# Blocks 12 and 13 mixed side by side by DMA, other margins in the plan, and a double pass taken out, in a fused Mamba, MLP and stream-mixing kernel

## The edit

A second pass of `rms_out(1, 1)` over the same tile is taken out, and the low part of `w_out` is computed inside the first tile's body instead of before it. The plan leaves more room between the stream products of TensorE and their copies. Blocks 12 and 13 get result and product buffers of their own; all eight of their products are made in turn, and both blocks' sums are done by accumulating DMAs, each block waiting only for its own. Block 13's adds leave VectorE. The products of block 15 are planned as soon as its mixers are ready, ahead of block 14's mixing.

```diff
                     for _ in dt:
                         pass
-                    rms_out(1, 1)
...
-                    dve.wait_ge(wo_hi, 1)
-                    v.scalar_tensor_tensor(wout_lo[:, :, :].rearrange("p h d -> p (h d)"), ...
+                    def wout_low():
+                        dve.wait_ge(wo_hi, 1)
+                        v.scalar_tensor_tensor(wout_lo[:, :, :].rearrange("p h d -> p (h d)"), ...
...
                         decay_scores(m, q, 0)
+                        if isinstance(m, int) and m == 0:
+                            wout_low()
...
             def prod_of(b, n):
-                return up_raw[:, n, :] if b in LATE and n >= 2 else prod[:, (shared.index(b) * 4 + n) % 2, :]
+                if b in PAIR:
+                    i = 2 * n + b - PAIR[0]
+                    return up_raw[:, 7 + i, :] if i < 7 else hm[:, 0, :]
+                return up_raw[:, n, :] if b in LATE and n >= 2 else prod[:, n % 2, :]
 
             def mix_of(b):
+                if b in PAIR:
+                    return up_raw[:, 5 + b - PAIR[0], :]
                 return up_raw[:, b - LATE[0], :] if b in LATE else mix[:, turn[b] % MX, :]
-            MOVED = range(10, 13)
+            MOVED = range(10, 12)
+            PAIR = (NBLK - 4, NBLK - 3)
...
+            def product_number(b, n):
+                return (shared.index(b) - (len(PAIR) if b in LATE else 0)) * 4 + n
...
-                                at = bank_session(now[0] + 0.5, "transpose", b)
+                                at = bank_session(now[0] + 1.3, "transpose", b)
                                 due["transpose copy", b] = scalar_slot(max(at + 0.5, due.get(("logits", b - 1), 0) + 0.5))
-                                bank[0] = due["transpose copy", b] + 0.65
+                                bank[0] = due["transpose copy", b] + 1.2
...
                                 shared.append(b)
+                                if b in PAIR:
+                                    if b == PAIR[0]:
+                                        assert now[0] > LAST
+                                        wide.append([now[0] + 0.3, move_pair()])
+                                    continue
+                                if b in LATE:
+                                    for n in range(4):
+                                        due["product", b, n] = max(now[0] + 0.2, free[0])
+                                        free[0] = due["product", b, n] + 1.2
...
-                                        at = bank_session(now[0] + 0.4, "branch transpose", b)
+                                        at = bank_session(now[0] + (0.4 if m == NA - 1 else 1.2), "branch transpose", b)
                                         due["x pre copy", b] = scalar_slot(at + 0.3)
-                                        due["branch", b] = tensor_slot(due["x pre copy", b] + 0.4)
+                                        due["branch", b] = tensor_slot(due["x pre copy", b] + (0.4 if m == NA - 1 else 1.1))
...
+                    def move_pair():
+                        for b in PAIR:
+                            init_mix(b)
+                        done = {}
+                        for n in range(4):
+                            for b in PAIR:
+                                due["pair product", b, n] = max(now[0] + 0.2, free[0])
+                                free[0] = due["pair product", b, n] + 1.2
+                                due["pair add", b, n] = max(due["pair product", b, n] + 1.7, done.get(b, 0) + 0.1)
+                                done[b] = due["pair add", b, n] + ADD
+                            while due["pair add", b, n] - 1.7 > now[0]:
+                                yield None
+                        for b in PAIR:
+                            while done[b] > now[0]:
+                                yield None
+                            dve.wait_ge(pair_moved[b - PAIR[0]], 64)
+                            yield from mix_stats(b)
...
+                    def pair_add(b, n):                          # on GpSimd
+                        moved = pair_moved[b - PAIR[0]]
+                        if n == 0:
+                            pool.wait_ge(ini_ready, inits.index(b) + 1)
+                        else:
+                            pool.wait_ge(moved, 16 * n)
+                        pool.wait_ge(pair_ready, 2 * n + b - PAIR[0] + 1)
+                        pool.dma_start(mix_of(b), prod_of(b, n), accum_op=ALU.add).then_inc(moved, 16)
...
+                    def pair_product(b, n):                      # on ScalarE
+                        act.wait_ge(hres_ready, UNIT[b // CA] + 1)
+                        act.wait_ge(x1_ready, NBLK)
+                        act.wait_ge(up_done, NI)
+                        for ii in range(4):
+                            ins = a.activation(prod_of(b, n)[:, ii * P:ii * P + P], xs[:, b % XS, n * P:n * P + P],
+                                               ACT.Copy, scale=block_mixer(b, ii, n))
+                        ins.then_inc(pair_ready, 1)
```

More of the change, by code:

```diff
@@ L957, in _ @@
                         z_silu(0, 0, i)
-                    dve.wait_ge(wo_hi, 1)
[L959 to L962, removed]
+                    def wout_low():
+                        dve.wait_ge(wo_hi, 1)
+                        v.scalar_tensor_tensor(wout_lo[:, :, :].rearrange("p h d -> p (h d)"),
+                                               wout_raw[:, :, :].rearrange("p h d -> p (h d)"), 0.5,
+                                               wout_hi[:, :, :].bitcast(F32).rearrange("p h d -> p (h d)"),
+                                               ALU.mult, ALU.subtract).then_inc(wo_lo, 1)
                     def gate_low(j0, j1):
@@ L1387, in mamba_mlp_mhc @@
             mix_moved = sem("mixing_products_added_by_dma")
+            pair_ready = sem("pair_mixing_products_ready")
+            pair_moved = [sem(f"pair_block{t}_products_added_by_dma") for t in range(2)]
             mx_step = sem("mixing_steps")
@@ L1818, in plan @@
                         def plan(n):
-                            k = i * 4 + n
+                            k = product_number(b, n)
                             t = due["share", b] if n == 0 else due["product", b, n - 1]
[L1821 to L1824, removed]
+                            due["product", b, n] = scalar_slot(max(t + 1.3, adds.get(k - 2, 0) + 0.7, free[0]))
                             free[0] = due["product", b, n] + 1.2
@@ L1830, in add_products @@
                             init_mix(b)
[L1831 to L1837, removed]
+                            for n in range(2):
+                                while i > 0 and i * 4 + (-1 if i - 1 in MOVED else n - 2) not in adds:
+                                    yield None
+                                plan(n)
                         for n in range(4):
-                            k = i * 4 + n
+                            k = product_number(b, n)
                             while due["product", b, n] + 1.3 > now[0]:
@@ L1852, in add_products @@
                             yield 0.65
-                        added(dve, i * 4 + 3)
+                        added(dve, product_number(b, 3))
                         yield from mix_stats(b)
@@ L2064, in add_product @@
                             .then_inc(mix_moved, 16)
-                    for _, (kind, *n) in planned(("out scale", "x1 scales", "mix scale", "add"), -1, 1e9):
+                    def pair_add(b, n):
[6 more added lines that the diff above has]
+                        pool.dma_start(mix_of(b), prod_of(b, n), accum_op=ALU.add).then_inc(moved, 16)
+                    for _, (kind, *n) in planned(("out scale", "x1 scales", "mix scale", "add", "pair add"), -1, 1e9):
+                        if kind == "pair add":
+                            pair_add(*n)
                         if kind == "add":
@@ L2142, in branch_share @@
                             act.wait_ge(a_out, 32 * NA)
-                        if b in LATE:
+                        if b in LATE or b in PAIR:
                             act.wait_ge(up_done, NI)
@@ L2150, in branch_share @@
                         ins.then_inc(ini_ready, 1)
+                    def pair_product(b, n):
[6 more added lines that the diff above has]
+                        ins.then_inc(pair_ready, 1)
                     def product(b, n):
-                        k = shared.index(b) * 4 + n
+                        k = product_number(b, n)
                         act.wait_ge(hres_ready, UNIT[b // CA] + 1)
@@ L2166, in x1_again @@
                         else:
-                            act.wait_ge(prod_ready, shared.index(b) * 4 + 4)
+                            act.wait_ge(prod_ready, product_number(b, 4))
                         a.activation(xs[:, b % XS, :], xs[:, b % XS, :], ACT.Identity,
@@ L2177, in streams_work @@
                         for _, step in planned(("transpose copy", "exps", "x pre copy", "branch copy", "share",
```

(4 more changed lines are left out.)

## The program it belongs to

```python
x = hidden_states                                    # 2 x 1024 tokens, 512 features
x = x + layernorm(attn(layernorm(x)))
x = x + layernorm(ffn(layernorm(x)))

def attn(x):
    h = x + mamba2(rmsnorm(x) * ln1_w, ...)          # in-projection, conv, scan in chunks, gate, w_out
    h2 = rmsnorm(h) * ln2_w
    return h + silu(h2 @ gate_w.T) * (h2 @ up_w.T) @ down_w.T     # 1792 hidden features

def ffn(x):                                          # four streams of 128 features in each token
    x_norm = x * rsqrt(mean(x * x) + eps)
    H_res = sinkhorn(x_norm @ W_res.T + base, 50 iterations)      # 4 x 4 for each token
    H_pre, H_post = softmax(x_norm @ W_pre.T + b0), softmax(x_norm @ W_post.T + b1)
    H_res = (1 - g) * I + g * H_res
    y = einsum("btnc,btn->btc", x_streams, H_pre) @ W_branch
    return einsum("btij,btjc->btic", H_res, x_streams) + y * H_post
```

## Where the time went without the edit

| what | value |
|---|---|
| time, median of 3 runs | 958.41 us (956.3 to 959.62) |
| the profiled execution's own time | 955.84 us |
| its span | 954.1 us |
| TensorE busy | 790.3 us (83%) |
| VectorE busy | 797.1 us (84%) |
| ScalarE busy | 432.1 us (45%) |
| GpSimd busy | 141.2 us (15%) |
| VectorE busy, 860 to 900 us | 39.87 of 40 us |
| VectorE busy, 900 to 955 us | 43.77 of 55 us |

### One profiled run, no edit

The page is one execution under the profiler, slowest core; times in us unless marked ns, Lnnn a source line. Parts: engine busy times, 40 slices in busy tenths (PEclk is TensorE's granted clock), DMA queues, the critical chain, the costliest instruction groups (busy, mean ns, idle before and its releaser), DMA issues.

```text
span 954.1 us, 18048 instructions
## 1 busy us (share of the span) xinstructions
PE 790.3 (83%) x5408; PEld 706.3 (74%) x5408; DVE 797.1 (84%) x3837; ACT 432.1 (45%) x1120; POOL 141.2 (15%) x291
## 2 busy tenths in 40 slices
PE   4799999999997898999999999999999999921000
PEld 4688788788775876999998899898899899820000
DVE  6988888898786466479899799798898998999987
ACT  6446556555566444231324622732822643712453
POOL 2123223213121000100102101001011020020221
PEclk9899999999999999999999999999999999955555
DMA  9001011011024254621323222133232232101421
GB/s 338 39 24 67 1 67 66 18 48 44 22 80 186 95 153 137 204 59 57 100 68 100 87 70 101 56 103 98 56 115 93 61 103 76 45 23 23 78 55 45
DMA packets 35877, 77.71 MB, mean 81 GB/s; under 512 B 4304, under 2 KB 6992, under 8 KB 35280
## 3 DMA queue, kind: packets, MB, share of 16 engines
q1 hardware_dynamic: 34064, 73.58, 23.3%
q0 software_dynamic: 1728, 3.15, 1.9%
HBM read 57.31 MB, written 16.25 MB: 77 GB/s over the span
## 4 chain that ended last, share of the span: by engine, by line
PE 33%; DVE 20%; ACT 5%; DMA 3%; issue 3%; POOL 1%; SPq 0%; POOLq 0%; DVEq 0%; ACTq 0%
PE bank L170 20%; PE bank L2251 10%; DVE colv L1708 2%; DVE colv L1705 2%; DVE pm L1711 2%; DVE rowv L1698 2%; DVE pm L1701 2%; DMA down_lo_scr<-dn_lo 2%; DVE rowv L1695 2%; ACT prod L2158 2%; PE bank L2273 2%; DMA dn_raw<-in_down_w 1%; PE bank L2263 1%; DVE th L1495 1%; DVE g_lo L1503 1%
## 5 line engine op out<-in xcount | busy, mean ns | idle before, releaser
L170 PE MATMUL bank<-h_hi,up_hi 128*128 128x256 f32 x448 | 128.5, 287 | 3.8 <-DVE up_lo L1463 3.8
L170 PE MATMUL bank<-h_hi,gate_hi 128*128 128x256 f32 x448 | 127.4, 284 | 0.7 <-PEq L308 0.7
L170 PE MATMUL bank<-h_lo,up_hi 128*128 128x256 f32 x448 | 126.6, 283 | 0.0
L170 PE MATMUL bank<-h_hi,up_lo 128*128 128x256 f32 x448 | 126.6, 283 | 0.0
L170 PE MATMUL bank<-h_hi,gate_lo 128*128 128x256 f32 x448 | 125.4, 280 | 0.0
L170 PE MATMUL bank<-h_lo,gate_hi 128*128 128x256 f32 x448 | 124.9, 279 | 0.0
L2107 ACT CAST g_hi<-th 128x256 fp32r<-128x256 f32 x100 | 40.5, 405 | 136.7 <-DVE th L1495 136.7
L1079 PE MATMUL bank<-u_hi,win_hi 128*128 128x256 f32 x320 | 98.7, 308 | 3.1 <-DVE u_lo L758 1.4
L2100 ACT ACTIVATE th<-bank 128x256 f32<-128x256 f32 x100 | 38.3, 383 | 138.7 <-PE bank L170 138.5
L2251 PE MATMUL bank<-dn_hi,g_hi 128*128 128x512 f32 x224 | 90.6, 404 | 2.7 <-DVE g_lo L1503 2.7
L1079 PE MATMUL bank<-u_hi,win_lo 128*128 128x256 f32 x320 | 91.2, 285 | 0.0
(11 more groups left out here) (232 smaller groups left out, 2125.0 us busy)
## 6 DMA issues: line engine op xcount, KB each, us to landing
dn_lo<-down_lo_scr SPq DMA_DIRECT2D x98, 256.0 KB, 2.7
x_t<-in_x SPq DMA_DIRECT2D x8, 512.0 KB, 4.5
h_scr<-h SPq DMA_DIRECT2D x8, 512.0 KB, 2.6
h2t_scr<-h2t SPq DMA_DIRECT2D x8, 512.0 KB, 2.9
h_first<-h2t_scr SPq DMA_DIRECT2D x8, 512.0 KB, 3.8
hm<-h_scr SPq DMA_DIRECT2D x8, 512.0 KB, 4.4
xs<-in_x SPq DMA_DIRECT2D x8, 512.0 KB, 4.6
gate_raw<-in_gate_w SPq DMA_DIRECT2D x1, 3584.0 KB, 17.4
```

The costliest lines, as they stand in the source:

```text
L170: ins = t_.matmul(out, wv[:, j, k * P:k * P + P], hv[:, m % 2, k, :], start=(n == 0), stop=(n == 3 * KD - 1))
```

## Measured

New time over old: 0.9878, so faster.

The changed kernel takes 945.91 us (median of 4 runs, 944.48 to 947.75) against 957.45 us (4 runs, 956.30 to 959.62) before: 11.5 us less, a ratio of 0.9878 with a 95% interval of 0.9851 to 0.9904. The forecast of 951.5 us, with 947.5 to 956.5 us as its range, had the sign and fell short of the size. The profiled execution took 944.48 us, its span is 942.7 us.

What follows compares the result with a forecast made beforehand. VectorE was taken to set the end after the last MLP product, with TensorE losing 7.2 us in the middle. Terms 1.0 + 1.5 + 3.0 + 1.8 = 7.3 us off 958.4 gave about 951; predicted 951.5 us, range 947.5 to 956.5.

Steps and rivals of the forecast that it cites:

- the start: Before the MLP tiles: dropping the 0.99 us second pass and moving w_out's 2.28 us low part saves about 1 us.
- the middle: TensorE loses 7.2 us at the branch products; later slots find operands ready, counted as 1.5 us after give-back.
- the tail: Four 0.68 us adds leave VectorE, 2.3 us, plus 0.7 us for waits on block 13's late products: 3.0 us.
- the end: At the very end, block 15's products start with the mixers, so the last add comes some 1.8 us earlier.
- part of this comes back as a later Sinkhorn chain: In the middle, part of TensorE's 7.2 us gain is lost to a later Sinkhorn chain, leaving 1.5 us.
- The way in which it might have ended slower: Tail: eight DMA adds run serially, 30 us to near 938 us; VectorE waits, time about 962 us; slower chance 0.08.

## Review

### Why the prediction had the direction right and the size too small

The main cause of the measured 11.5 us is the wider room in the plan ahead of the branch products (the small transposes and matmuls of a block's weighted stream sum, which stand between the MLP products on TensorE). With all the wider room put back, there and at the stream transposes, the changed kernel took 952.24 instead of 945.91 us; with the wider room alone, the kernel before took 951.31 instead of 957.91. That it is the room at the branch products is read from the stretch of the seven MLP tiles, from the first to the last `mlp_out` (VectorE's add of an MLP tile to its residual): 452.47 us with all the old room, 444.56 us with the old room at the stream transposes alone, 444.07 us in the changed kernel. TensorE runs its matmuls in a fixed order, and in the kernel before eleven of these small matmuls came up 0.2 to 1.4 us before their operand from ScalarE or VectorE was there, with MLP products behind them. One such place in the timeline of TensorE before:

```profile
612.32 0.28 PE L170 MATMUL bank<-h_lo,up_hi 128*128 128x256 f32 x1
613.96 0.33 PE L2280 MATMUL bank<-ident,ybr 128*128 128x128 f32 x1 [1.36 <-DVE ybr L1742]
614.06 0.47 PE L2251 MATMUL bank<-dn_hi,g_hi 128*128 128x512 f32 x1
```

From 385 to 838 us TensorE is the busiest engine (439.70 of 453 us, VectorE 396.68), and a wait there moves the MLP products behind it. With the old room in the changed kernel TensorE is idle for 12.73 us of the stretch, with the new room for 5.89 us: 6.8 of the 8.4 us won. Point by point, each term of the forecast with what was measured of it:

| term | forecast | measured | from |
|---|---|---|---|
| the start: second pass gone, w_out's low part moved | 1.0 | about 0.9 | start of the first tile's residual add, mean of the six traces with the new and the two with the old start (65.5 and 66.4 us) |
| the middle: room at the stream products | 1.5 | 5.0 | first mlp_out to the end, with and without it (559.4 and 564.4 us) |
| the tail: four adds off VectorE, late products | 3.0 | 2.6 to 2.9 | blocks 12 and 13 put back: stretches, time |
| the end: block 15's products first | 1.8 | 1.7 to 1.9 | products put back: last chain's end to the end, first mlp_out to the end |

- The step that failed is the middle, the net gain from more room at TensorE's stream products: "part of this comes back as a later Sinkhorn chain. I take 1.5 us." It was mis-sized; measured were 4.8 to 5.0 us net. The trace before has 7.2 us of waits at the branch products between 400 and 832 us, on the engine that bounds the stretch, and the forecast cut them to a fifth by a loss that no row showed. In fact the stretch of the seven MLP tiles gained 8.1 to 8.4 us from the room, more than these waits, and 3.3 us came back behind it.
- The loss was real, and most of it had another mechanism than the one named. From the last mlp_out to the end 3.3 us were lost with the room, equally in both kernels that had it. Of this, 2.2 us are one order: ScalarE did block 9's normalisation, whose scales stood on GpSimd behind the last tile's, ahead of the copy of the last tile's transposes, so that the last chain's input came 2.2 us later behind the last mlp_out (and VectorE, too, stood 2.92 us for the same normalisation). With that normalisation planned later, these 2.2 us were back and the stretch from the last mlp_out to the end was 2.7 us shorter, though the time, 945.09 us, isn't shown to differ from 945.91; the cause of what remains stays open. The seven chains ahead of the last one don't show the delay that was feared: counted from the first mlp_out, only the fourth and fifth tiles' got their input later, by 0.6 and 0.3 us, and the seventh's came 3.6 us earlier (411.2 us, 414.9 before the change).
- That the room at the transposes bought 0.5 us and the room at the branch products 7.9 us was not foreseen either; the forecast read the waits at the branch products alone and gave one figure for both.
- The start, the four adds and the order of block 15's products came within 0.4 us of the forecast. With block 13's adds taken off VectorE the last chain is 81.00 us instead of 82.60; a further 1.0 us of that term lies behind the chain. The last add is bound by VectorE's own order and not by ScalarE. The start's 0.9 us are seen at 65 us only: at the first mlp_out, at 385 us, the six traces with the new start stand at 385.4 us in the mean and the two with the old one at 384.9 us. In four of the six a section at about 320 us took 1.3 to 1.6 us longer at a lower granted clock, as told in the last section, so that what the start is worth at the end can't be read from these traces.
- The way in which it might have ended slower, the pair's eight DMA adds one after another for 30 us, didn't come: they were issued from 902.0 to 917.6 us, 16 us for eight, and the statistics of the first block began at 922.04 us with no wait before them. The Trainium skill, "DMA: Bandwidth & Descriptors", section "SWDGE vs HWDGE vs iDMA", says that an accumulating DMA has to be issued by GpSimd; here GpSimd issues them all, and the software queue went from 3.15 to 4.20 MB, four more adds of 256 KB; no run tries another engine.
- The terms as measured add up to about 10.4 us. The measured 11.5 us hold about 1 us more, less than the 3.4 us by which the stretch ahead of the first mlp_out varies between six traces with the same start.

### What to carry to other kernels

Waits of the engine that bounds a stretch, in a fixed order, can be worth their whole length there: take the list of them as the first size of the gain, and look for the give-back in the rows, by name, instead of discounting it. The list is not exact: here 6.9 us of listed waits at the branch products stood against 7.9 us of the stretch, and 3.8 us of waits at the transposes and logits stood in a kernel whose stretch was only 0.5 us longer. A plan that is shifted in one place changes which of two nearly simultaneous steps comes first on every engine; look behind the gain for a step of the piece that sets the end that now stands behind an unimportant one (here 2.2 us for one block's normalisation). When several constants are widened at once, put each back by itself: here the pair at the branch products carried nearly all of the gain and the pair at the transposes brought the loss.

### What the runs showed of the hardware that was not expected

The stretch ahead of the first mlp_out, where the changed kernel and five of the variants have the same work up to details of the plan, ended at 383.3 to 386.7 us. About half of that is one place. The view by windows of two kernels with the same start, 320 to 330 us (PE, PEld, DVE, ACT, POOL busy, then TensorE's granted clock): first the changed kernel, then the one with block 15's products put back.

```profile
320.00:330.00 10.00, 7.49 (x62) 7.32 (x63) 4.35 (x8) 5.99 (x14) 0.00 (x0) 1.00 0.49 176
```

```profile
320.00:330.00 10.00, 6.77 (x44) 6.40 (x43) 2.98 (x6) 4.99 (x11) 0.09 (x1) 0.83 0.26 105
```

A granted clock of 0.83 is a mixture of the two levels, 2.4 and 1.2 GHz. In the second kernel eight transposes of 128x128 behind a 2.50 us wait of TensorE took 1.97 us, in the first 1.09 us behind the same wait, and from their start to the product behind TensorE's next wait of 0.73 us were 6.22 us instead of 4.63. So the same code lost 1.6 us in one execution and not in the other. Of the six traces with the new start the two at 1.00 in this stretch reached the first mlp_out at 383.3 and 384.4 us, the four at 0.83, where this section took 1.3 to 1.6 us longer, at 385.6 to 386.7 us; both traces with the old start are at 1.00. Each trace is one execution; how often it happens in the timed ones can't be seen. This is why differences between these kernels are taken from the first mlp_out on, and why the time alone doesn't separate variants 1 to 2 us apart.

Two accumulating DMAs in flight for two destinations hardly slowed each other: 3.7 us from issue to landing (median) for the pair's adds against 3.3 us for a single chain's, and 3.3 us for the pair's too in the trace of the changed kernel with the old room.
